# A graph network's mask row as float32r instead of bfloat16

### Which function is being tuned?

```python
h = jnp.maximum(_layernorm(x, axis=-1), 0.0)
xn = _bn(h, g0, be0)
# layer 1: norm = dinv[src] * ew * dinv[dst]
h = _bn(relu(segment_sum(norm[:, None] * xw[src], dst) + xw / deg[:, None] + b1), g1, be1)
# layers 2 and 3
agg = segment_sum(ew[:, None] * h[src], dst)
h = _bn(relu(agg @ Wrel + brel + h @ Wroot), g, be)
out = x + h
```

### What does the change do?

The mask row (in DRAM and in SBUF) becomes float32 and is read by the product as float32r, and the row of ones becomes float32r, written by a VectorE copy of the float32 ones instead of a GpSimd memset. One memset fewer is counted in the setup.

```diff
-    r_neg_edge = dram("row_neg_edge", (EP,), BF)
+    r_neg_edge = dram("row_neg_edge", (EP,))
...
-        ones_row = sb("ones_row", [1, 128], BF)
+        ones_row = sb("ones_row", [1, 128], FR)
...
-        STEPS, CONSTANTS = 27, 10
+        STEPS, CONSTANTS = 27, 9
...
-            neg, same_row = ph.sb("neg_edge", [PS, TS], BF), ph.sb("same_row", [PS, TS], BF)
+            neg, same_row = ph.sb("neg_edge", [PS, TS]), ph.sb("same_row", [PS, TS], BF)
...
-            pad_b, pad_m = ph.sb("pad_zero", [1, EP - E], BF), ph.sb("pad_mask", [1, EP - E], BF)
+            pad_b, pad_m = ph.sb("pad_zero", [1, EP - E], BF), ph.sb("pad_mask", [1, EP - E])
...
-                pool.memset(ones_row[:, :], 1.0).then_inc(cst, 1)
...
+                dve.tensor_copy(ones_row[:, :], ones[0:1, :])
...
-            ss, mk = ph.sb("ed_same", [C, ES, CW], BF), ph.sb("ed_mask", [1, ES, CW], BF)
+            ss, mk = ph.sb("ed_same", [C, ES, CW], BF), ph.sb("ed_mask", [1, ES, CW])
...
-                        pe.matmul(o, ones_row[:, :], mk[:, j, :], start=True, stop=False)
+                        pe.matmul(o, ones_row[:, :], mk[:, j, :].bitcast(FR), start=True, stop=False)
...
-            mk = ph.sb("ed_mask", [1, slots, CW], BF)
+            mk = ph.sb("ed_mask", [1, slots, CW])
...
-                        pe.matmul(o, ones_row[:, :], mk[:, j, :], start=n != 2, stop=False, skip_group_check=n == 2)
+                        pe.matmul(o, ones_row[:, :], mk[:, j, :].bitcast(FR), start=n != 2, stop=False, skip_group_check=n == 2)
```

### What does the profiler show before the change?

How to read it: one execution, slowest core, us unless ns; L and a number is a source line. 1 busy time by engine, 2 the same in 40 slices (tenths; PEclk the granted TensorE clock), 3 DMA queues, 4 the chain that set the end, 5 groups by cost and what they waited for, 6 DMA issues and landing times. The chain is left out here.

```text
span 3587.7 us, 52481 instructions
## 1 busy us (share of the span) xinstructions
PE 2928.9 (82%) x12445; PEld 1950.7 (54%) x12445; DVE 2609.5 (73%) x5600; ACT 2322.1 (65%) x4070; POOL 1329.2 (37%) x1194
## 2 busy tenths in 40 slices
PE   3666499999996799999999999589999999444543
PEld 2665255555553567777777676455555555333432
DVE  6998488888887688888888888468777778433332
ACT  4999276777764688778778877346666666333331
POOL 1657555555551322222222220122322220266476
PEclk9999699999998899999999999799999999555555
DMA  5998489899895899999999999589999998899997
GB/s 195 347 343 300 138 331 331 331 332 333 333 333 226 264 349 338 342 342 339 340 341 340 332 342 318 190 288 339 347 344 346 345 344 311 317 367 363 383 356 233
DMA packets 344639, 1142.11 MB, mean 318 GB/s; under 512 B 55625, under 2 KB 103266, under 8 KB 294386
## 3 DMA queue, kind: packets, MB, share of 16 engines
q1 hardware_dynamic: 221468, 933.98, 69.3%
q0 software_dynamic: 62656, 77.70, 12.9%
q10 hardware_dynamic: 60438, 129.60, 10.1%
HBM read 625.81 MB, written 515.28 MB: 318 GB/s over the span
## 5 line engine op out<-in xcount | busy, mean ns | idle before, releaser
L1203 POOL DMA_INDIRECT l_ed_gathered<-agg_rows,pos_cols x392 | 433.5, 1106 | 1463.0 <-PE l_ps L1215 705.3
L1111 DVE TENSOR_TENSOR l_dn_hi<-l_dn_hi,l_dn_top 128x512 fp32r<-128x512 f32 x784 | 500.7, 686 | 240.4 <-ACT l_dn_top L1079 240.4
L1052 PE MATMUL l_ps<-l_dn_top,wroot_top 128*128 128x512 f32 x1176 | 503.2, 428 | 89.9 <-ACT l_dn_ho L1066 41.9
L1066 ACT ACTIVATE l_dn_ho<-l_ps,bias_fold 128x512 f32<-128x512 f32 x588 | 394.8, 681 | 156.4 <-PE l_ps L1052 154.7
L1079 ACT ACTIVATE l_dn_top<-l_dn_hi 128x512 fp32r<-128x512 f32 x784 | 447.5, 623 | 52.0 <-DMA l_dn_hi<-h_dense 52.0
L1052 PE MATMUL l_ps<-l_dn_top,wroot_rest 128*128 128x512 f32 x1176 | 466.2, 396 | 0.0
L1052 PE MATMUL l_ps<-l_dn_hi,wroot_top 128*128 128x512 f32 x1176 | 465.8, 396 | 0.0
L1641 POOL DMA_INDIRECT out<-out_rows_dst,out_cols x196 | 305.0, 1556 | 288.2 <-DMA out<-out_od_ot 187.3
L709 PE MATMUL l_ps<-l_dn_columns,w_fold 128*128 128x512 f32 x784 | 382.1, 611 | 30.5 <-ACT l_dn_ho L744 30.5
L1100 DVE BATCH_NORM_STATS2 bn_stats_all<-l_dn_ho 128x512 f32 (+1 forms) x588 | 365.2, 676 | 2.4 <-ACT l_dn_ho L1066 2.0
L1662 PE MATMUL out_ps<-ident,out_od_hi 128*128 128x128 f32 x784 | 191.9, 426 | 185.5 <-ACT out_od_hi L1650 185.5
(11 more groups left out here) (237 smaller groups left out, 5793.9 us busy)
## 6 DMA issues: line engine op xcount, KB each, us to landing
h_dense<-l_dn_ho SPq DMA_DIRECT2D x196, 1024.0 KB, 9.7
l_dn_hi<-h_dense SPq DMA_DIRECT2D x196, 1024.0 KB, 10.1
l_dn_rows<-h_rows SPq DMA_DIRECT2D x98, 520.0 KB, 6.6
h_rows<-norm_ln_ho SPq DMA_DIRECT2D x97, 520.0 KB, 4.3
h_dst<-l_ed_ho SPq DMA_DIRECT2D x98, 512.0 KB, 6.3
l_ed_hd<-h_dst ACTq DMA_DIRECT2D x98, 512.0 KB
h_dense<-l_dn_ho SPq DMA_DIRECT2D x98, 512.0 KB, 10.9
out_od_hi<-h_dense SPq DMA_DIRECT2D x98, 512.0 KB, 15.1
```

The costliest lines, as they stand in the source:

```text
L1052: ins = pe.matmul(o, a, b, start=t == 0, stop=t == len(terms) - 1)
L1066: act.activation(ho[:, j, m, c * CW:(c + 1) * CW], ps[:, u % 2, 0:CW], ACT.Relu, bias=bf[:, m:m + 1]).then_inc(rl[j], 1)
L1111: dve.tensor_tensor(rest[:, j, k, cc], hi[:, j, k, cc], top[:, j % 2, k, cc].bitcast(FP), ALU.subtract).then_inc(spl[j], 1)
L1203: pool.indirect_dma_start(tg[:, j, g, :], None, tab[n - 1][:, :], bass.IndirectOffsetOnAxis(ap=pos_c[:, t:t + 1], axis=0)).then_inc(gat[j] ...
```

### How fast was the old version?

| what | us |
|---|---|
| median of 3 runs | 3589.26 (3580.71 to 3590.02) |
| profiled execution, its own time | 3589.54 |
| its span | 3587.7 |
| TensorE (PE) busy | 2928.9 (82%) |
| VectorE (DVE) busy | 2609.5 (73%) |
| ScalarE (ACT) busy | 2322.1 (65%) |
| GpSimd (POOL) busy | 1329.2 (37%) |
| mask products, layer 1 (line 895) | 98, 0.384 each, its load 0.090 |
| mask products, layers 2 and 3 (line 1269) | 147, 0.390 each, its load 0.091 |
| a float32r product of layer 2 (line 1276, hd_top by wroot_top) | 0.497, its load 0.187 |

### What was expected?

TensorE was taken to come nearest to setting the layers' pace, with transfers the next limit in layer 2. Savings of 15, 15 and 8 us, 38 us in all, gave 3551 us, range 3520 to 3592.

### Faster or slower?

The kernel now needs 0.82% more time.

The changed kernel takes 3614.53 us in the median (3607.76 to 3619.04, 8 runs), the kernel before, timed beside it, 3584.54 us (3580.25 to 3590.02, 8 runs). The ratio is 1.0082 with a 95% interval of 1.0070 to 1.0093: slower by 25 to 33 us. The profiled execution of the changed kernel took 3608.69 us (span 3606.9), at the low end of its runs, and the one of before 3589.54, at the high end of its own, so the two traces differ by only 19 us.

A forecast was written before the change was run, and what follows sets the result against it.

The forecast's parts named there:

- That TensorE sets the pace of the layers: Three layers: TensorE busy 717.98 of 795, 958.10 of 1010, 784.61 of 840 us, so time taken out should mostly shorten them.
- That three steps around the mask product cost 0.29 us too much: Steps into, of and after the mask product take 0.98 us against 0.69 plain; 245 places, 71 us at most.
- the 38 us that the forecast subtracted: Expected saving in the layers: 15 us in each of the first two and 8 in the third, somewhat over half.
- That the change of number type holds the weight loads back, so that one type would free them: At the mask product: loads do not run ahead across a type change; with one type they hide behind the matmul before.
- The way to the other side: Mask product's loads held back by its one partition: 0.1 us more on 245 products, 3612 us at worst; slower given 0.08.
- That the wider rows and the setup copy cost below 1 us: Mask row's doubled bytes and the setup copy: below 1 us in all.

### Why was the prediction wrong?

The main cause of the measured outcome: the mask product contracts over one partition while its neighbours contract over 128, and across that change the weight load is not hidden behind the running matmul, before the change (three steps of 0.98 us where plain ones take 0.69) as after it (1.09 us). This load in the open became twice as long with the type, 0.181 us instead of 0.090, at 245 places. Per place the mask product's own step grew from 0.31 to 0.43 us and the step into it shrank from 0.33 to 0.32. In the median of each layer's places the three steps together grew by 0.10 to 0.11 us, which on 245 places is 25 to 27 us, and 25 to 33 were measured (3614.5 against 3584.5 us, ratio 1.0082, 1.0070 to 1.0093). The longer load makes up 0.091 us of this per place, 22 us in all; what the other 0.01 to 0.02 us per place come from is open. With only the product put back to bfloat16, and the rows left in float32, the kernel took 3589.2 us against 3586.3 before: 0.72 of the 0.82% came back.

- **That TensorE sets the pace of the layers** held, and more than was allowed for. The forecast passed on little over half of a saving in TensorE time, because ScalarE's evictions and a DMA share of 0.99 seemed to stand close behind. When the mask product in bfloat16 was spread over 128 partitions, 0.29 us fell away at each place, 71 us in all, and the kernel became 66 us faster (3519.7 us, ratio 0.9814, 0.9798 to 0.9831): more than nine tenths came through. Of the 25 to 27 us that the change added to TensorE's steps all came through, as 30 were measured.
- **That three steps around the mask product cost 0.29 us too much** was right: 0.98 us before, 0.69 in both kernels whose mask product has 128 partitions. But the change took none of it away, so the 38 us that the forecast subtracted were not won at all.
- **That the change of number type holds the weight loads back, so that one type would free them**: this is the step that failed. The mask product differed from its neighbours in two ways, type and partition count, and the rows of before could not tell which of them counted. With one type on both sides and still one partition, no step lost its excess (0.32, 0.43 and 0.34 us). Over 128 partitions the three steps take 0.69 us with a bfloat16 product among float32 ones as with a float32r one (3519.7 and 3520.3 us). Over 64 partitions in float32r the excess is back (one run, 3612.6 us, steps 0.32, 0.43, 0.34).
- **The way to the other side**, loads held back by the one partition and 0.1 us more at each of 245 places, 3612 us, was the mechanism that acted, and its size was right (3589 and 25 make 3614; the 3612 named for it is 2 us short). It was given a chance of only 0.08, though the rows held nothing that set type above partition count.
- **That the wider rows and the setup copy cost below 1 us** is not settled. The kernel with wide rows and the bfloat16 product lies 0.10% above the kernel before, with an interval from 0 to 0.19%, so up to 7 us. The setup copy shows no cost: layer 1 begins at 391.1 us in the changed kernel and at 391.2 before. Of the 3 us, 2 stand in the mask product's own step (0.324 us instead of 0.315 at 245 places), perhaps from its stride of two elements; whether the transfers have a part in the last one is open.

TensorE's load times hardly depend on the number of partitions: 0.181 us for a float32r load of one partition, 0.183 for 64, 0.189 for 128. The Trainium skill, "TensorE: Matmul & The Clock Gate", section "LDWEIGHTS (loading the stationary operand)", says that a load's time goes by its columns and not by the contraction size; the trace agrees. The same page of the Trainium skill, section "Weight-path perf modes — Fast Weight Load (FWL) and DoubleRow", has loads of 128 columns whose type is not float32 at about twice the speed. The trace agrees for bfloat16, with 0.090 us, but float32r goes with float32: 0.181 us here over one partition and 0.189 over 128, where the float32 loads of layer 1 take 0.188.

The section "The mechanism" of that page of the Trainium skill says at one place that a load overlaps running matmuls only when its row group differs, and at another that it is also pulled ahead when it goes to the background weight buffer. The measurement decides, and the first is not so here: between products over the same 128 partitions each load starts with the matmul before its own (1993.04 for a matmul at 1993.26), and it is where the rows change from 128 to 1 or 64 that the load costs time. No run here shows which buffer a load goes to.

### What carries over to other kernels?

Read the start-to-start steps of TensorE around an odd product, not its own duration, and add the steps into, of and behind it. Whether a load's record starts with the matmul before it or with its own is a hint and no more: with the bfloat16 product over 128 partitions it stood with its own, and the steps still summed to 0.69 us. Where a small product sits among products over 128 partitions, give it 128 partitions too, with zeros in the rest: here that took 66 us of 3586 off, with no extra matmul and no extra transfer, only a larger tile and one memset more in the setup, while its number type then made no difference. And where an odd one differs from its neighbours in two properties, change one at a time before either is blamed.

### What did the runs show of the hardware that had not been expected?

- The partition count, and not the number type, decided whether a weight load cost time. 1 among 128 costs 0.29 us over three plain steps in bfloat16 (0.98 us against 0.69) and 0.40 in float32r (1.09 us), and 64 among 128 in float32r costs the same 0.40; 1 after 1 adds no more than a plain step of 0.23 us (its load started 0.24 us before its matmul); bfloat16 among float32 over 128 costs nothing (0.69 us). Whether it is the count itself or the part of the array's rows that it reaches is open.
- A DMA share of 0.99 was not a limit. In layer 2 the kernel before moved 336 GB/s at 0.99; with the float32r mask product over 128 partitions it was 344 GB/s at the same 0.99, and the layer got shorter with TensorE's work. A share that high did not mean that no more could be moved: there were at least 8 GB/s left.
